# Window attention: twelve middle tiles written out instead of a loop over pairs of tiles

## The edit

The hardware loop over the pairs of tiles 2 and 3, 4 and 5, ..., 12 and 13 is replaced by a Python loop, so that all twelve tiles stand one after the other in the program of each of the four compute engines, with constants where the loop's register was. The instructions that work on data, their order on each engine and what they wait for stay as they are. SyncE's program is the same.

```diff
--- before.py
+++ after.py
@@ -538,9 +538,8 @@
 
         tile(0, 0, "first")
         tile(1, 1, "mid")
-        with eng.Fori(1, TILES // 2 - 1) as u:
-            tile(u * 2, 0, "mid")
-            tile(u * 2 + 1, 1, "mid")
+        for t in range(2, TILES - 2):
+            tile(t, t % 2, "mid")
         tile(TILES - 2, 0, "late")
         tile(TILES - 1, 1, "last")
         tile(TILES, 0, "drain")
```

## The program it belongs to

```python
def _L0_tok_ref(x, qkv_w, qkv_b, proj_w, proj_b):
    B, H, W, C = x.shape
    hd = C // NH
    N = WH * WW
    xw = x.reshape(B, H // WH, WH, W // WW, WW, C).transpose(0, 1, 3, 2, 4, 5).reshape(-1, N, C)
    qkv = xw @ qkv_w.T + qkv_b
    qkv = qkv.reshape(-1, N, 3, NH, hd).transpose(2, 0, 3, 1, 4)
    q, k, v = (qkv[0], qkv[1], qkv[2])
    q = _rope2(q.reshape(-1, WH, WW, hd)).reshape(-1, NH, N, hd)
    k = _rope2(k.reshape(-1, WH, WW, hd)).reshape(-1, NH, N, hd)
    scale = hd ** (-0.5)
    attn = jax.nn.softmax(q * scale @ jnp.swapaxes(k, -2, -1), axis=-1)
    out = (attn @ v).transpose(0, 2, 1, 3).reshape(-1, N, C)
    out = out.reshape(B, H // WH, W // WW, WH, WW, C).transpose(0, 1, 3, 2, 4, 5).reshape(B, H * W, C)
    return out @ proj_w.T + proj_b
...
h = _L0_tok_ref(x, L0_tok_qkv_w, L0_tok_qkv_b, L0_tok_proj_w, L0_tok_proj_b)
h = h + _L0_attn_ref(_layernorm(h, axis=-1), ...)
h = h + _L0_ffn_ref(_layernorm(h, axis=-1), ...)
```

## Baseline

| | before |
|---|---|
| time, median of 3 runs | 760.67 us (759.89 to 762.02) |
| time of the profiled execution | 761.0 us |
| its span in the profile | 759.2 us |
| TensorE matmul busy | 700.4 us, 92% |
| VectorE busy | 458.5 us, 60% |
| ScalarE busy | 442.5 us, 58% |
| GpSimd busy | 264.6 us, 35% |
| mean granted TensorE clock | 0.97 |
| window attention | from about 14 to 247 us of the span |

### Profiler output for the unedited kernel

The page is one execution under the profiler, slowest core; times in us unless marked ns, Lnnn a source line. Parts: engine busy times, 40 slices in busy tenths (PEclk is TensorE's granted clock), DMA queues, the critical chain, the costliest instruction groups (busy, mean ns, idle before and its releaser), DMA issues. The chain is left out here.

```text
span 759.2 us, 22838 instructions
## 1 busy us (share of the span) xinstructions
PE 700.4 (92%) x8977; PEld 468.5 (62%) x8977; DVE 458.5 (60%) x744; ACT 442.5 (58%) x861; POOL 264.6 (35%) x284
## 2 busy tenths in 40 slices
PE   4599999999997989999999969997999798899997
PEld 3366666666655569667666969994555233466664
DVE  3499899999997552247769600002888545255555
ACT  2267777777765547433333647774888667444442
POOL 2978989898980153000000000000000077222220
PEclk9699999999999999999999989999999899799999
DMA  3032222332000263023343300000000000011111
GB/s 93 2 90 81 63 71 83 117 90 69 28 30 2 44 143 54 2 54 64 74 94 95 74 16 1 1 1 1 1 0 1 0 0 1 0 44 42 41 42 57
DMA packets 55067, 33.51 MB, mean 44 GB/s; under 512 B 25067, under 2 KB 51289, under 8 KB 55001
## 3 DMA queue, kind: packets, MB, share of 16 engines
q1 hardware_dynamic: 52086, 31.72, 16.1%
q10 hardware_dynamic: 2914, 0.84, 0.5%
HBM read 20.49 MB, written 4.72 MB: 33 GB/s over the span
## 5 line engine op out<-in xcount | busy, mean ns | idle before, releaser
L1585 ACT ACTIVATE big<-bank,dvec 128x128 f32 x256 | 87.7, 366 | 90.9 <-PE bank L1509 86.4
L977 POOL CAST halves<-big 128x512 fp32r<-128x512 f32 x16 | 9.8, 612 | 317.0 <-ACT big L966 316.7
L1509 PE MATMUL bank<-big,wt 128*128 128x128 f32 x504 | 99.4, 299 | 0.4 <-ACT big L1585 0.4
L1515 PE MATMUL bank<-big,wt 128*128 128x128 f32 x464 | 91.5, 280 | 0.8 <-DVE wt L411 0.8
L775 ACT ACTIVATE big<-bank 128x1024 f32<-128x1024 f32 x64 | 65.6, 1025 | 41.5 <-PE bank L604 41.5
L704 DVE TENSOR_REDUCE big<-bank 128x16 f32<-128x1024 f32 x64 | 78.0, 1219 | 10.3 <-PE bank L591 10.1
L591 PE MATMUL bank<-big 32*64 32x256 f32 x1024 | 71.5, 394 | 13.1 <-POOL big L828 9.1
L1509 PEld LDWEIGHTS bank<-big,wt 128*128 128x128 f32 x504 | 72.7, 191 | 17.4 <-ACT big L1585 4.4
L707 DVE TENSOR_TENSOR big<-bank,big 128x1024 f32<-128x1024 f32 x64 | 78.4, 1225 | 3.8
L1515 PEld LDWEIGHTS bank<-big,wt 128*128 128x128 f32 x464 | 72.2, 197 | 1.0 <-DVE wt L411 0.9
L1778 PEld LDWEIGHTS bank<-big 128*128 128x128 f32 x256 | 47.0, 194 | 31.9 <-ACT big L1805 13.7
(11 more groups left out here) (172 smaller groups left out, 1360.9 us busy)
## 6 DMA issues: line engine op xcount, KB each, us to landing
big<-spread_mix SPq DMA_DIRECT2D x16, 512.0 KB, 6.2
big<-big SPq DMA_DIRECT2D x56, 128.0 KB, 2.0
big<-in_x SPq DMA_DIRECT2D x32, 128.0 KB, 2.5
big<-spread_in SPq DMA_DIRECT2D x16, 256.0 KB, 6.0
out<-big SPq DMA_DIRECT2D x32, 128.0 KB, 1.7
experts<-in_L_ffn_Wr SPq DMA_DIRECT2D x4, 512.0 KB, 4.4
const<-in_consts ACTq DMA_DIRECT2D x1, 450.0 KB, 4.4
spread_in<-wt ACTq DMA_DIRECT2D x8, 32.0 KB, 5.0
```

The source lines that it names most:

```text
L1509: pe.matmul(self.bank[g][k % 2], self.w_a, state, start=False, stop=True).then_inc(done[g], 1)
L1515: pe.matmul(self.bank[g][par], self.w_b[g], x, start=True, stop=False)
L1585: act.activation(self.state_at(k, g), self.bank[g][par], self.m.ACT.Tanh, bias=self.bias).then_inc(ready[g], 1)
```

## On the chip

Change in run time: +0.66%.

The written-out kernel is slower: 766.41 us against 761.92 us (medians of 6 runs each), ratio 1.0066 with a 95% interval of 1.0048 to 1.0084. Its profiled execution took 766.25 us (span 764.5 us).

The account below looks back on a forecast made before the run. VectorE was taken to set the pace from about 56 to 215 us; 1.3 us from register waits and 0.3 us from GpSimd made 1.6 us less, from 760.7 to 759.1 us, range 756.5 to 763.5 us.

Parts of the forecast that it names:

- the jump costs nothing: Loop's jump back, on VectorE's path: shuffles start every 12.97 us with or without it, so removing it brings nothing.
- the register waits cost 0.11 us a tile: VectorE's loop waits with counts from a register: constants save 0.11 us a tile, 1.3 us over twelve tiles.
- The further 0.3 us: GpSimd's gaps between operations shrink; it holds up the path by 1.3 us at tile 4, of which 0.3 us is counted.
- the fetching of new code is free on the path: TensorE's ten more written-out tiles: more code to read, set against the gain but given no time in the 1.6 us sum.
- a rival with a chance of 0.22: Whole kernel slower by over 0.3%, chance 0.22; its strongest way was TensorE running out of instructions, giving 765 us.
- some 430 matmuls: TensorE's code: the size taken for each of ten more written-out tiles that it has to read.
- the way to slower: TensorE runs out of instructions beside loads of x and experts' weights, about 0.5 us in each of twelve tiles: 765 us.

## Looking back

### Why the prediction was wrong

**The main cause.** Writing out TensorE's program makes the chip read 0.41 MB of instructions during the attention that it did not read before: the loop's body of two tiles, about 82 KB on TensorE, stayed held after its first round, and the blocks in the stretch from 100 to 216 us went from 1 to 21. With TensorE alone written out the kernel took 769.1 us against 760.9, with 25 more blocks; with the other three engines alone written out it took 759.9 us, with none of these blocks more. The blocks travel by DMA, as the kernel's own data do. A swap of q and k (the exchange of neighbouring rows by four DMAs, for which GpSimd waits) that meets one reaches GpSimd 3.9 to 4.6 us after its issue and not 2.6, the masked keys are late, and TensorE's scores and with them VectorE are late by 0.8 to 1.8 us in five of ten tiles. In a sixth tile TensorE itself had no instructions for 2.75 us. That a late swap costs by itself, without any new instruction, is shown by the looped kernel with a 32 KB transfer put ahead of each swap: 776.0 us, against 765.0 us with one of 244 bytes in its place and 759.8 us with none. That block and swap meet in one of the 16 DMA engines fits this and isn't shown, since the records don't name the engine.

**Right: the jump costs nothing and the register waits cost 0.11 us a tile.** The undisturbed tiles went from 12.97 to 12.88 us, and with all engines but TensorE written out most tiles took 12.86 us. That the attention took 1.2 us less there, near the 1.3 us forecast for these waits, is partly luck: where the kernel before waited for the swap of tile 4, this one didn't, and that tile alone took 1.1 us less (12.98 in place of 14.06). The further 0.3 us that the prediction counted on GpSimd's wait at tile 4 didn't come: TensorE waited 1.26 us there before and 1.37 us in the changed kernel.

**Wrong: that the fetching of new code is free on the path.** This is the step that failed: the sum had no term for it, only a rival with a chance of 0.22, and a loss of about 9.5 us should have stood there (the six late tiles of the changed kernel, summed). The prediction had one row on it, the written-out tile 14 at full pace (12.86 us), and said itself that little other DMA traffic ran beside it. That tile could not show the cost at all: the last swap of q and k is issued at 211.11 us, and the first new block comes at 215.9 us, so no swap was left to meet one. The stretch that could was the first round of the loop, tiles 2 and 3, and the tiles ahead of it: between 30 and 100 us the kernel before reads 9 blocks, and just there it had a swap whose issue took 3.15 us and not 2.39, and which reached GpSimd after 4.12 us, and a tile of 14.06 us. The prediction saw the result of this, the one wait of 1.3 us for GpSimd at tile 4, and booked it as a gap of GpSimd's that would shrink. It never asked why GpSimd was late only there. The prediction also gave a tile some 430 matmuls; the trace has about 315 (316 from 100.79 to 113.76 us).

```profile
67.33 3.15 SPq L881 DMA_DIRECT2D big<-big  x4
...
80.30 2.39 SPq L881 DMA_DIRECT2D big<-big  x4
```

These are two swaps of the kernel before in SyncE's queue: a block of instructions begins 1.9 us behind the issue of the first (69.2 us), and none comes beside the second.

**Half right: the way to slower.** The prediction named TensorE running out of instructions beside the loads, at 0.5 us a tile and 765 us. The size is near, which is luck, as the mechanism is the smaller part: the gaps in which TensorE has no instruction are 2.75 and 1.07 us, 3.8 of the 9.5 us, and the other 5.7 us fall in the five tiles behind a late swap. With the experts' loads moved out of the middle tiles the 2.75 us gap went, but another of 1.90 us opened where the loads had gone and other swaps were hit, so the kernel still took 768.4 us. The mechanism that carried most of the loss went over a third party, a DMA that GpSimd waits for, and was not named.

**Left open.** The attention lost 8.2 us at its end, the span 5.3 us and the median 4.5 us. In the profiled executions the difference lies behind the attention, where TensorE had the lower clock for 27.7 us and before for 34.2. The other runs point the same way. Two runs of the changed kernel at a mean granted clock of 0.970 took 768.1 and 767.4 us, and four of the kernel before at 0.969 to 0.970 took 760.5 to 761.7 us, 6.7 us less on average; at 0.976 to 0.977 it is 766.2 and 765.8 against 759.3 to 759.7 us, 6.4 us. So at an equal clock the change costs about 6.5 us by this comparison, which sets runs of two sessions side by side. Why the changed kernel was granted the higher clock more often (0.974 on average in six runs, against 0.971 in thirteen) stays open; the kernel with TensorE alone written out, whose later stages took as long as before, lost 8.2 us in its median.

**What the Trainium skill says to it.** The Trainium skill, page "Runtime: NRT & Kernel Launch", section "Instruction fetch mechanics", has TensorE's instruction memory as 128 KiB, refilled by DMA in blocks of 16 KiB. The traces agree: 0.41 MB in 25 blocks, a body of 82 KB held and one of 164 KB read again. The same section calls the cost of crossing a block mostly hidden and full unrolling preferred where possible; here the measurement decides otherwise, 4.5 us for 25 blocks with all engines written out. The skill's page "DMA: Bandwidth & Descriptors", section "Why a DMA increments its semaphore by 16 and not by 1", says that a DMA is complete only when each of its DMA engines has landed its share. The runs agree: one 32 KB packet ahead of each swap moved the median landing of the swaps' DMAs from 2.0 to 2.6 us.

### What to carry to other kernels

Before writing out a loop, look at the instruction queue in the stretch of the loop: if it is silent, the body is held, and written-out copies will be fetched beside the kernel's own transfers, as they were here. Writing out the three engines with little code was harmless (12.86 us a tile in place of 12.97, with no difference of the whole that is resolved: 759.9 us against 760.9); the one with most of the code did best looped, with a body that is held. A loop whose body is not held was worse than either (781.7 us with four tiles in the body). And when one tile of a steady pipeline is late, find out why it was late there: it may be the only sample in the trace of what the change does everywhere.

### What the runs showed of the hardware

- A loop body of about 82 KB on TensorE ran with one block of instructions read in 116 us; one of about 164 KB was read again in each round (78 blocks in all against 49), with gaps of 2.4 and 1.7 us behind the first jump back and of 3.1 and 1.5 us behind the second.
- TensorE stood for 2.75 us inside a group of matmuls that wait for nothing, while a 512 KB load was under way, and went on 1.4 us behind the end of a block of instructions; eight more such gaps, in four kernels, ended 1.3 to 1.7 us behind the end of a block.
- Five swaps of 4 x 128 KB that met a block of 16 KB reached GpSimd after 3.9 to 4.6 us in place of 2.6. In four of them the issue on SyncE took 2.99 to 3.64 us and not 2.39; in the fifth, and with a 32 KB packet on the swap's own queue, the landing alone was late (issue 2.39 and 2.41 us).
- A tiny DMA ahead of each of 14 swaps, which moves it by 0.67 us, cost 5.2 us by the medians (765.0 against 759.8 us), but only 0.14 us a tile in the steady rounds of the profiled execution.
